# Small operands of the node pass in one bank of PSUM

## What was changed

One PSUM tile of 176 fp32 values in each partition is taken. The softmax shares, the row sums and the bias (copied there once per stage) are written to it and read from it. The inverse roots of the second normalisation are too; those of the first, which meet an operand in PSUM on line 1636, stay in SBUF under another name. The instructions and their shapes are otherwise the same.

```diff
--- before.py
+++ after.py
@@ -1530,9 +1530,14 @@
         self.diff, self.sq, self.h, self.Y = (borrow(1, KB, F) for k in range(4))
         self.hT = borrow(1, KB // G, P)
         self.top, self.den, self.inv = (sb(k, [P, KB]) for k in ("n_top", "n_den", "n_inv"))
-        self.gaps, self.fade, self.dens, self.share = (sb(k, [P, KB, SLOTS]) for k in ("n_gaps", "n_fade", "n_dens", "n_share"))
+        self.gaps, self.fade, self.dens, self.share = (sb(k, [P, KB, SLOTS]) for k in ("n_gaps", "n_fade", "n_dens", "n_share0"))
+        small = ps("n_small", [P, KB * SLOTS + 2 * KB + F])
+        self.share = small[:, 0:KB * SLOTS].rearrange("p (k q) -> p k q", q=SLOTS)
+        self.total = small[:, KB * SLOTS:KB * SLOTS + KB]
+        self.rstd = small[:, KB * SLOTS + KB:KB * SLOTS + 2 * KB]
+        self.bias0 = small[:, KB * SLOTS + 2 * KB:]
         self.den1 = sb("n_den1", [P, KB])
-        self.total, self.ssq, self.root, self.rstd = (sb(k, [P, KB]) for k in ("n_total", "n_ssq", "n_root", "n_rstd"))
+        self.ssq, self.root, self.rstd0 = (sb(k, [P, KB]) for k in ("n_ssq", "n_root", "n_rstd0"))
         self.psT = [ps(f"n_psT{k}", [P, 3, P]) for k in range(2)]
         self.psR = [ps(f"n_psR{k}", [P, 3, P]) for k in range(2)]
         self.x_in, self.s_in, self.a_in, self.r_in = (sem(k) for k in ("n_x_in", "n_s_in", "n_a_in", "n_r_in"))
@@ -1597,6 +1602,8 @@
         if stage:
             s.sync()
         if stage == 0:
+            if c == 0:
+                s.done(nc.vector.tensor_copy(self.bias0, M.bias0[:, :]))
             dve.wait_ge(self.s_in, 16 * (c + 1))
             s.done(nc.vector.reduce_max(self.top[:, :], S[:, :, :, MAX], AX.X))
             s.sync()
@@ -1624,18 +1631,18 @@
             s.done(nc.vector.tensor_tensor(self.num[:, :, :, :], S[:, :, 0:2, 0:F], S[:, :, 2:4, 0:F], ALU.add))
             s.sync()
             s.done(nc.vector.tensor_tensor(acc[0][:, :, :], self.num[:, :, 0, :], self.num[:, :, 1, :], ALU.add))
-            s.done(nc.vector.tensor_tensor(acc[1][:, :, :], X[:, :, :], along(M.bias0[:, :], KB), ALU.add))
+            s.done(nc.vector.tensor_tensor(acc[1][:, :, :], X[:, :, :], along(self.bias0, KB), ALU.add))
             s.sync()
             nc.vector.tensor_tensor(self.Y_in(), acc[0][:, :, :], acc[1][:, :, :], ALU.add).then_inc(self.xs_used, 1)
             dve.wait_ge(self.rooted, 2 * c + 1)
-            s.done(nc.vector.reciprocal(self.rstd[:, :], self.root[:, :]))
+            s.done(nc.vector.reciprocal(self.rstd0[:, :], self.root[:, :]))
             dve.wait_ge(self.root_ready, 2 * c + 2)
             s.sync()
             m = KB // 2
             for k in range(2):
                 s.done(nc.vector.tensor_tensor(acc[0][:, m * k:m * k + m, :],
                                                self.psR[k][:, :, :].rearrange("p n (a f) -> p (n a) f", f=F),
-                                               rep(self.rstd[:, m * k:m * k + m], F), ALU.mult))
+                                               rep(self.rstd0[:, m * k:m * k + m], F), ALU.mult))
             dve.wait_ge(self.xs_used, c + 1)
             s.sync()
             s.done(nc.vector.tensor_tensor(acc[1][:, :, :], self.Y_in(), acc[0][:, :, :], ALU.add))
```

## The computation

```python
h = jnp.maximum(_layernorm(x, axis=-1), 0.0)
x = x + _L0_gnn_ref(h, edge_index, edge_attr_2, ...)   # segment sums(msg * att) + h @ root_weight + bias
h = jnp.maximum(_layernorm(x, axis=-1), 0.0)
x = x + _L1_gnn_ref(h, edge_index, edge_attr_32, ...)  # max(segment maxima, h)
h = jnp.maximum(_layernorm(x, axis=-1), 0.0)
x = x + _L2_gnn_ref(h, ...)                            # relu(segment sums + self loop)
h = jnp.maximum(_layernorm(x, axis=-1), 0.0)
x = x + _L3_gnn_ref(h, edge_index, ...)                # two convolutions over the edges
```

## The kernel as it stood

| | before |
|---|---|
| median of 3 runs | 5039.71 us (5032.54 to 5040.48) |
| profiled execution | 5033.25 us, span 5031.1 us |
| GpSimd (POOL) busy | 3704.8 us, 74% |
| VectorE (DVE) busy | 3158.5 us, 63% |
| TensorE (PE) busy | 1897.7 us, 38% |
| ScalarE (ACT) busy | 1211.5 us, 24% |

### Profiler output for the unedited kernel

One profiled execution on the slowest core, in us unless ns is written; L12 is line 12 of the kernel. 1 busy time (PEld: TensorE's weight loads), 2 busy tenths in 40 slices (PEclk: granted clock), 3 DMA queues, 4 the chain that ended last, 5 costly groups with the idle time before them and its releaser, 6 DMA issues. The chain is left out here.

```text
span 5031.1 us, 31801 instructions
## 1 busy us (share of the span) xinstructions
PE 1897.7 (38%) x6434; PEld 1290.7 (26%) x6434; DVE 3158.5 (63%) x8218; ACT 1211.5 (24%) x2584; POOL 3704.8 (74%) x3172
## 2 busy tenths in 40 slices
PE   1366555661222222226666664333333222222220
PEld 0133322331111111113333332332232122222210
DVE  3477777884555555547666665776775566666665
ACT  0123222331222222212222222222221222222212
POOL 7577777446777777767777776777777788888864
PEclk7677788885555555556666666555555555555555
DMA  7622222223333333323333333455554444444448
GB/s 302 233 78 78 78 81 85 84 62 98 100 99 97 95 98 99 100 62 66 63 64 64 63 64 58 119 131 134 115 117 91 101 114 101 107 110 98 98 89 322
DMA packets 395774, 530.10 MB, mean 105 GB/s; under 512 B 248521, under 2 KB 281210, under 8 KB 380858
## 3 DMA queue, kind: packets, MB, share of 16 engines
q1 hardware_dynamic: 108458, 283.02, 16.3%
q0 software_dynamic: 166208, 97.04, 15.1%
q10 hardware_dynamic: 120912, 148.02, 9.2%
HBM read 337.20 MB, written 190.62 MB: 105 GB/s over the span
## 5 line engine op out<-in xcount | busy, mean ns | idle before, releaser
L1243 POOL DMA_INDIRECT sums<-e_part,sum_at x392 | 675.2, 1722 | 202.4 <-issue 110.4
L1218 PE MATMUL e_psV<-e_V,e_same 128*128 128x33 f32 x1176 | 288.2, 358 | 715.0 <-ACT e_part L1938 454.3
L1218 PEld LDWEIGHTS e_psV<-e_V,e_same 128*128 128x128 f32 x1176 | 262.3, 287 | 776.1 <-issue 750.7
L1243 POOL DMA_INDIRECT square_sums<-e_part,square_at x196 | 384.5, 1962 | 80.7 <-issue 57.3
L1377 PE MATMUL e_psB<-e_WB,e_hT 128*128 128x512 f32 x392 | 325.9, 928 | 303.9 <-DVE e_prod L1441 303.9
L585 PE MATMUL e_psX<-e_WB,e_hT 128*128 128x425 f32 x392 | 250.8, 731 | 257.0 <-DVE e_prod L724 233.8
L498 POOL DMA_INDIRECT softmax<-e_new,softmax_at x196 | 193.5, 987 | 183.0 <-DVE e_new L716 132.0
L286 PE MATMUL e_psT<-ident,e_h 128*128 128x128 f32 x294 | 106.6, 430 | 575.2 <-ACT e_h L1926 208.9
L286 PE MATMUL e_psT<-ident,H 128*128 128x128 f32 x98 | 33.7, 448 | 751.3 <-ACT H L279 751.3
L257 ACT ACTIVATE e_sq<-e_diff 128x256 f32<-128x256 f32 x147 | 61.2, 416 | 925.3 <-DVE e_diff L252 925.3
L888 POOL DMA_INDIRECT maxes<-e_new,max_at x196 | 224.4, 1145 | 75.9 <-issue 60.1
(11 more groups left out here) (306 smaller groups left out, 7267.3 us busy)
## 6 DMA issues: line engine op xcount, KB each, us to landing
H<-softmax ACTq DMA_DIRECT2D x33, 1632.0 KB, 7.3
softmax<-H SPq DMA_DIRECT2D x1, 53312.0 KB, 145.1
e_nA<-maxes ACTq DMA_DIRECT2D x33, 1584.0 KB, 8.0
maxes<-zeros SPq DMA_DIRECT2D x49, 1056.0 KB, 6.1
sums<-zeros SPq DMA_DIRECT2D x49, 528.0 KB, 5.1
e_keys<-keyT_src SPq DMA_DIRECT2D x98, 256.0 KB, 3.7
e_keys<-keyT_dst SPq DMA_DIRECT2D x98, 256.0 KB, 3.3
d_S<-square_sums SPq DMA_DIRECT2D x17, 792.0 KB, 8.4
```

Source lines behind the costliest of these rows:

```text
L1218: last = nc.tensor.matmul(psV[:, j, :], same[:, j, :], V[:, j, 0:width], start=True, stop=not first)
L1243: nc.gpsimd.indirect_dma_start(out=sums, out_offset=rows_at(at, G * g + j), in_=part[g % 2][:, j, :], in_offset=None, compute_op=ALU.add). ...
```

## Expected

GpSimd, issuing indirect gathers and adds, was taken as the bound. Per chunk, 2.6 us at most plus about 0.5 less about 1.1 gives net 2.0 us, times 33 is 66 us: 5040 - 66 = 4974 us, range 4935 to 5015 us.

## Timing with the edit

Run time went down by 1.5%.

| | before | after |
|---|---|---|
| median of 4 runs | 5040.09 us | 4962.49 us |
| fastest and slowest run | 5032.54 to 5040.88 us | 4960.02 to 4967.32 us |
| span of the profiled execution | 5031.1 us | 4958.2 us |

The ratio after to before is 0.985, with a 95% interval of 0.9833 to 0.9868: 77.6 us faster. In the after kernel the lines of the node pass stand 7 lines further down: the multiply with the shares, line 1622, is now line 1629, and the halving sum behind it, line 1624, is line 1631.

The account below looks back on a forecast made before the run.

Parts of the forecast that it names:

- A PSUM operand did not slow VectorE: Line 1622 and four short instructions: not slowed by a PSUM operand, about 1.05 ns per further element from PSUM or SBUF.
- the four short instructions: Lines 1607, 1627, 1645, 1658, about 0.96 us each: about 0.5 us gained per chunk, blocking only starts that fall into them.
- 2.6 us per chunk at most: Line 1622, the 3.35 us multiply: an add starting inside takes 4.18 us against 1.57 us, so at most 2.6 us gained.
- given back: About 1.1 us per chunk lost again, as earlier GpSimd runs into line 1624, on two SBUF tiles, or awaits its adds' landing.
- 2.0 x 33 = 66 us: Net gain of 2.0 us for each of 33 chunks, nearly all on the path, as GpSimd sets both stages' end.
- VectorE has slack: In the stretches where the change acts, GpSimd bounds the time and VectorE has slack; no size given.
- way to the other side: PSUM neither frees GpSimd nor reads at full rate; line 1622 3.35 us longer, about 5150 us; chance of slower 0.05.

## Looking back

### Why the prediction was right

**The direction and the main cause held.** The prediction was 4974 us, because VectorE instructions that read two SBUF tiles would no longer hold GpSimd's next start; 4962.49 us was measured, 77.6 us less than before where 66 were forecast. The cause is that GpSimd is indeed no longer held at the start of its indirect DMAs by the instructions of which one operand was moved to PSUM. Before, 34 such starts fell into the 3.35 us multiply with the shares and lost 70.3 us in all; with the shares in PSUM, 62 starts fell into it and lost 2.5 us. GpSimd's delay over both stages, the time that its indirect DMAs take above 1.57 us (adds) or 0.94 us (gathers), fell from 194.6 to 117.2 us, its busy time in them by 74.7 us, and the span by 72.9 us. An addition of zeros, 3.35 us long and put behind that multiply in the kernel after, confirms it: with the zeros in SBUF 44 starts in it lost 76.8 us, with the zeros in PSUM 73 starts lost 2.4 us, and the kernels took 5034.4 and 5003.9 us. The Trainium skill, SBUF — State Buffer, section "Who interferes with whom", says that a VectorE instruction with two SBUF inputs contends with a GpSimd instruction that reads SBUF, and one with at most one SBUF input, outside its two-port modes, does not. The traces here agree with both halves, with these numbers; what the start of an indirect DMA reads from SBUF, no run here isolates.

**A PSUM operand did not slow VectorE.** The prediction said so from two instructions of different sizes, 553 ns for 384 elements with an operand in PSUM and 958 ns for 768 from SBUF, read as 1.05 ns for each further element in both. One difference between two forms gives the rate of neither, so this reading was weaker than it was put. The result bears out its conclusion: the same multiply took 3351 ns before and 3347 after, and three of the four short instructions 958 and 954.

**The terms of the sum, one by one.** For the multiply 2.6 us per chunk at most was set, from one add that had started early in it; the mean is (70.3 - 2.5) / 33 = 2.1 us. For the four short instructions 0.5 us was set; (31.8 - 3.5) / 33 = 0.86 us was measured, mostly in two of them: 32 starts in 33 chunks fell into the bias addition and lost 16 us, and 19 fell into the first subtraction of the row sums and lost 11 us. As given back 1.1 us was set, on the halving sum behind the multiply and in waits for landing; on the halving sum it was (24.9 - 3.5) / 33 = 0.65 us, and GpSimd's idle time in the two stages rose by 1.7 us in all, 0.05 us per chunk. 2.1 + 0.86 - 0.65 = 2.3 us, times 33 is 76 us, where 2.0 x 33 = 66 us stood. The undersized gain of the short instructions and the oversized return make up the difference, less the oversized first term.

**The parts in time.** With the shares alone in PSUM the kernel was 39.5 us faster than before, with all but the shares 25.8 us faster. So the short instructions carry about four tenths of the gain, and not the sixth that 0.5 against 2.6 us gave them.

**"VectorE has slack" did not mean that its work is free.** The prediction let VectorE's time off the path. It did no harm here, because VectorE's instructions kept their lengths. But one more 3.35 us instruction per chunk, in the form that does not hold GpSimd, cost some 46 us, where it adds 105 us to VectorE's busy time. GpSimd hardly waited longer for VectorE. In the first of the two stages, 30 us longer than in the kernel after, its wait for VectorE's results went from 11.2 to 12.9 us, and its wait for the landing of its own earlier adds from 57.8 to 100.3 us. Adds that had one of the node pass's large loads in flight 2.5 us after their start landed after 7.0 us, the others after 3.4 us. The second stage was 15 us longer, by GpSimd's busy time, as other starts were held in later instructions with two SBUF inputs. That VectorE's time acts through the moments at which those loads start is argued from this and not shown. The prediction's way to the other side, a multiply 3.35 us longer in each chunk, was priced by the hold alone; what it would have cost was not measured.

**What stays open.** The two parts together give some 10 us less than the whole. That starts freed from one instruction fall into the next that still holds them is seen in the sums (37.4 us in place of 31.8 with the shares alone); that this explains all of the 10 us was not shown. Nor was it shown why the added instruction with its zeros in PSUM puts more adds beside the loads. Of the delay, 117.2 us are left; the largest part that was not moved is some 29 us over 32 starts in the maximum over the four slots, 1.75 us long and with both inputs in SBUF.

### What to carry to other kernels

Where GpSimd's indirect DMAs set the pace, compare their durations with their shortest, and look at which VectorE instruction is in flight when each long one starts. If it reads two SBUF tiles, try one of them in PSUM: a small broadcast operand that a long instruction reads could be moved here at no cost in VectorE's time. The one instruction of 3.35 us had held GpSimd for 70.3 us in all, the four of 0.96 us for 31.8 us. Expect a part of the gain back on the next instruction that still reads two SBUF tiles. Before giving VectorE more work, look at what GpSimd waits for: with one more instruction there, its waits for the landing of its adds grew from 57.8 to 100.3 us in one stage.

### What the runs showed of the hardware that was not expected

**Only the start of an indirect DMA is held, and the hold is one-sided.** A GpSimd indirect DMA that has started ahead of a VectorE instruction with two SBUF inputs is not lengthened by it: where an addition of zeros from SBUF, 3.36 us long, was put behind the multiply, 23 indirect DMAs started 0.01 to 0.31 us ahead of it, and the gathers among them took 0.94 to 1.02 us, the one add 1.61 us. Ten adds of the kernel before that started some 0.02 us behind the start of a 1.75 us instruction with two SBUF inputs took 3.21 to 3.23 us. Nor is VectorE held: the 33 multiplies before took 3347 to 3357 ns, though 27 of them started with an indirect DMA in flight. The Trainium skill, SBUF — State Buffer, section "SBUF: two separate sides", says that whichever of the two starts first gets the shared ports for its whole instruction and the other blocks fully. For VectorE ahead of GpSimd the traces agree: in the kernel before, an add that started 0.61 us into the multiply took 4.18 us and ended 1.44 us after the multiply's end, 0.13 us less than its plain 1.57 us. For an indirect DMA ahead of VectorE they do not, and the measurement decides.

**A GpSimd tensor instruction does hold VectorE.** In the last layer, not touched by the change, the timeline after has:

```profile
4878.50 3.41 POOL L2073 TENSOR_TENSOR H<-H 128x1536 f32<-128x1536 f32 x1
4878.91 3.06 DVE L2082 TENSOR_SCALAR d_count<-d_S 128x48 f32<-128x48 f32 x1 [3.66 <-DMA d_S<-square_sums]
...
4892.27 0.20 DVE L2082 TENSOR_SCALAR d_count<-d_S 128x48 f32<-128x48 f32 x1 [0.68 <-DMA d_S<-square_sums]
```

A VectorE instruction of 0.20 us takes 3.06 us when it starts 0.41 us into GpSimd's addition, and ends 0.06 us after it. The Trainium skill's rule just named holds here: the one that started first kept the other out. The kernel before shows the same (its longest took 3435 ns, the median 204), and the two stages before this layer account for the whole fall of the span, so it has no part in the gain. These additions are 61.9 us of GpSimd's busy time before, which is thus not of indirect DMAs alone.
